# Scaling rows in VectorE's copies, squares on GpSimd, and six matmul pairs inside each GELU cycle

### What does this kernel compute?

```python
xn = layernorm(x)                                   # x: (2, 8192, 1024)
# attention: 16 heads of 64, keys and values from a strided convolution of xn
att = softmax(q @ k.T * scale); out = (att @ v) @ out_w.T + out_b
# feed-forward, d_ff = 4096
def ternary_linear(x, w):
    alpha = mean(abs(w)); w_t = sign(w) * (abs(w) > 0.5 * alpha)
    rms = sqrt(sum(x * x, -1)) / sqrt(d)
    return (x / (rms + 1e-8)) @ w_t.T
y = x + out + ternary_linear(gelu(ternary_linear(xn, w_up)), w_down)
```

### What was edited?

The rows stay unscaled. VectorE takes every up pair out of PSUM and multiplies it with the norm factor of its rows (float32, broadcast over the partitions, two buffers). GpSimd makes the squares and their sums. In a GELU cycle TensorE does the values of the cycle before first, then six up pairs in turn in pW3, pW[0] and pW[1], and then the next two score tiles. The sum over the squares (S) is made when a unit's 16 up pairs are issued, not after 14. The order of work in VectorE's cycle changes, the cycles in which a block's sums are inverted are chosen to miss the up copies, and the first output row tile has a buffer of its own.

```diff
@@ stream, plan
     yield "G", 0
     for s in range(NPR):
-        if s == 14:
-            yield "S", 0
         yield "U", NPR + s
+    yield "S", 0
...
+BURST_BANK = (2, 0, 1, 2, 0, 2)
...
-                for n in range(4 if seq[k][0] == "U" else 1):
+                for n in range(len(BURST_BANK) if seq[k][0] == "U" else 1):
...
-            if kind == "S" and c >= gelu_at[x] + (2 * NSQ + 1 if x < NFU - 1 else NSQ + 2) and c > ...
+            if kind == "S" and c >= gelu_at[x] + 2 * NSQ and c > ...
@@ square_plan
+            c = GELU_AT[u] + k * (SUMS_AT[u] - GELU_AT[u]) // NSQ
+            at.setdefault(c, []).append((u, k))
@@ GpSimd
+        def sum_squares(u, k):
+            e.wait_ge(a_g, 4 * u + k // 2 + 1)
...
+            e.tensor_tensor(sqb(u)[:, :], h, h, ALU.mult).then_inc(g_sq, 1)
+            e.wait_ge(g_sq, (NSQ - 1) * u + k)
+            e.tensor_tensor(hacc[:, :], hacc[:, :], sqb(u)[:, :], ALU.add).then_inc(g_acc, 1)
@@ ScalarE
-        def up_out(q):
...
-            s.activation(pre[:, lo:lo + SLICE], bass.AP(pW3, 0, [[1024, 128], [512, 2], [1, TS]]),
-                         AF.Identity, bias=0.0, scale=1.0).then_inc(a_up, 1)
@@ VectorE
-        def scale_rows(u):
...
-            v.tensor_tensor(rows, rows, bass.AP(bcf, 0, [[TS, 128], [0, NPR], [1, TS]]), ALU.mult).then_inc(v_xf, 1)
...
-            v.tensor_copy(pre[:, lo:lo + SLICE],
-                          bass.AP(pW3, 0, [[1024, 128], [512, 2], [1, TS]])).then_inc(v_up, 1)
+            v.tensor_tensor(bass.AP(pre, PORD[k] * SLICE, [[FG * TS, 128], [TS, 2], [1, TS]]),
+                            bass.AP(pW[UP_BANK[q]], 0, [[1024, 128], [512, 2], [1, TS]]),
+                            bass.AP(bcf[u % 2], 0, [[TS, 128], [0, 2], [1, TS]]), ALU.mult).then_inc(v_up, 1)
...
             for p in pieces(c):
-                if p[0] == "U" and p[3] == NPR and BY_DVE[p[1]]:
+                if p[0] == "U" and p[3] == NPR:
                     up_out(p[1])
@@ TensorE
+                if UP_BANK[q] < 3:
+                    t.wait_ge(a_e, 2 * GELU_AT[u - 1] + UP_BANK[q] + 1)
+                take_banks(UP_BANK[q])
...
         for c in range(NPAIR + 1):
+            if GELU_C.get(c, NFU - 1) < NFU - 1:
+                values(c - 1)
+                for p in pieces(c):
+                    feed_forward(p)
+                scores(2 * c + 2)
+                scores(2 * c + 3)
+                continue
             scores(2 * c + 2)
```

More of the change, by code:

```diff
@@ L120 @@
 HB_TERN = max(TERN_NO[v] for v in TERN_NO if 3 <= VL[v][3] < 7)
-THR0, XF0 = 9, 12
+THR0, XF0 = 9, 15
 def pace():
@@ L153 @@
 VISITS, VISIT_AT, THR_PE = pace()
-UP_AT = [max([XF0 + 1] + [VISIT_AT[v] + 2 for v in TERN_NO if VL[v][1] == 0 and VL[v][2] // 2 == p]) for p in PORD]
+UP_AT = [max([XF0] + [VISIT_AT[v] + 2 for v in TERN_NO if VL[v][1] == 0 and VL[v][2] // 2 == p]) for p in PORD]
 DN_AT = [max(VISIT_AT[v] for v in TERN_NO if VL[v][1] == 1 and VL[v][2] == fc) + 2 for fc in DORD]
@@ L175, in stream @@
         for s in range(NPR):
-            if s == 14:
-                yield "S", u + 1
             yield "U", NPR * (u + 2) + s
+        yield "S", u + 1
     yield "G", NFU - 1
-    for i in range(3):
+    for i in range(4):
         yield "D", 4 * (NFU - 2) + i
     yield "S", NFU - 1
-    for i in range(3, 8):
+    for i in range(4, 8):
         yield "D", 4 * (NFU - 2) + i
+BURST_BANK = (2, 0, 1, 2, 0, 2)
 def plan():
@@ L230, in plan @@
             kind, x = seq[k]
-            if kind == "S" and c >= gelu_at[x] + (2 * NSQ + 1 if x < NFU - 1 else NSQ + 2) and c > max(n for n in gap if gap[n][-1][0] == "D" or x < 7):
+            if kind == "S" and c >= gelu_at[x] + 2 * NSQ and c > max(n for n in gap if gap[n][-1][0] == "D" or x < 7):
                 burst.setdefault(c, []).append((kind, x, 0, 1))
@@ L257 @@
 DN_NO = [sum(not b for b in DN_BURST[:i + 1]) for i in range(4 * NFU)]
-BY_DVE = [any(p[0] == "U" and p[1] == q for c in BURST for p in BURST[c]) for q in range(NPR * NFU)]
-UP_NOS = [1 + sum(BY_DVE[n] == BY_DVE[q] for n in range(q)) for q in range(NPR * NFU)]
+UP_BANK = [3] * (NPR * NFU)
+for _u in range(NFU - 1):
+    for _i, _b in enumerate(BURST_BANK):
+        UP_BANK[NPR * (_u + 1) + _i] = 3 if _b == 2 else _b
+assert all([p[1] for p in BURST[GELU_AT[u]] if p[0] == "U"] == list(range(NPR * (u + 1), NPR * (u + 1) + len(BURST_BANK)))
+           for u in range(NFU - 1))
 def dn_groups(c):
@@ L267, in out_cycle @@
 def out_cycle(blk):
+    ups = set(UP_DONE.values())
     c = CPB * (blk + 1) + 5
-    while c < NPAIR and any(len(dn_groups(k)) for k in range(c - 2, c + 2)):
+    while c < NPAIR and (any(len(dn_groups(k)) for k in range(c - 2, c + 3)) or c + 1 in ups or c in GELU_C):
         c += 1
@@ L281, in square_plan @@
 def square_plan():
-    at, taken = {}, set(OUTC) | {c + 1 for c in OUTC}
+    at = {}
     for u in range(NFU):
-        c = GELU_AT[u] + 1
         for k in range(NSQ):
[L287 to L291, removed]
+            c = GELU_AT[u] + k * (SUMS_AT[u] - GELU_AT[u]) // NSQ
+            at.setdefault(c, []).append((u, k))
     return at
 SQ_C = square_plan()
-XF_AT = [XF0] + [UP_DONE[NPR * u - 1] + 5 for u in range(1, NFU)]
-XF_C = {c: u for u, c in enumerate(XF_AT)}
-XO_LOAD, XO_ADD = {FULL + 1: [0, 1]}, {FULL + 4: [0, 1]}
+XO_LOAD, XO_ADD = {GELU_AT[0] + 12: [0], FULL + 1: [1]}, {SUMS_AT[0] + 4: [0], FULL + 4: [1]}
 for _t in range(2 * NFU - 2):
@@ L364, in build_nc @@
     halo_t = sb("halo_t", [128, G * NOWN], BF16)
-    bcf = sb("bcf", [128, TS], BF16)
+    bcf = [sb(f"bcf{i}", [128, TS], F32) for i in range(2)]
     scope_f = ExitStack()
@@ L404, in build_nc @@
     ring = [sb(f"ring{i}", [128, 2 * D], BF16, scope_r) for i in range(3)]
+    xo0 = sb("xo0", [128, 1024], F32, scope_r)
     scope_r.close()
@@ L470, in build_nc @@
     d_tl, v_cmp, v_tern = sems("d_tl", 16), sem("v_cmp"), sem("v_tern")
-    v_xf, d_xf, d_r1, d_bcf = sem("v_xf"), sem("d_xf"), sem("d_r1"), sem("d_bcf")
+    d_xf, d_r1, d_bcf = sem("d_xf"), sem("d_r1"), sems("d_bcf", 2)
     d_wst, d_ring1, d_ring, v_up = sems("d_wst", 3), sems("d_ring1_", 3), sems("d_ring", 3), sem("v_up")
@@ L475, in build_nc @@
     d_at, d_af = sem("d_at"), sem("d_af")
[L476 to L479, removed]
+    g_fold, g_sq = sem("g_fold"), sem("g_sq")
+    a_dn, v_dn = sem("a_dn"), sem("v_dn")
+    p_up, a_g, g_acc, p_ss, v_ss, a_l2, a_e2, v_rms, v_r2 = (
+        sem(n) for n in ("p_up", "a_g", "g_acc", "p_ss", "v_ss", "a_l2", "a_e2", "v_rms", "v_r2"))
     g_xo, p_dn, v_y, p_out, v_out = (sem(n) for n in ("g_xo", "p_dn", "v_y", "p_out", "v_out"))
@@ L525, in q_cols, with xo_of @@
                 qwT_in[:, lo:hi].rearrange("(g p) c -> p g c", p=128))
+    def xo_of(t):
+        return xo0 if t == 0 else xo[t % 2]
     def sqb(u):
@@ L629, in sp_program @@
             if t == 0:
-                e.wait_ge(v_acc, NSQ * NFU)
+                e.wait_ge(g_acc, NSQ * NFU)
                 e.wait_ge(p_ss, NFU)
@@ L766, in load_rows, with load_scale @@
                             ).then_inc(d_xf, 16)
-            e.dma_start(out=bcf[:, :], in_=bass.AP(r1_sc, u * TS, [[0, 128], [1, TS]])).then_inc(d_bcf, 16)
+        def load_scale(u):
+            if u >= 2:
+                e.wait_ge(v_up, NPR * (u - 1))
+            e.dma_start(out=bcf[u % 2][:, :], in_=bass.AP(r1_sc, u * TS, [[0, 128], [1, TS]])).then_inc(d_bcf[u % 2], 16)
         load_rows(0)
+        e.wait_ge(d_r1, 16)
+        load_scale(0)
+        load_scale(1)
         def xo_load(t):
@@ L774, in xo_load @@
                 e.wait_ge(d_yp[t % 2], 16 * (t // 2))
-            else:
+                if t == 2:
+                    e.wait_ge(v_tern, NTERN)
+            elif t == 1:
                 e.wait_ge(v_tern, NTERN)
-            e.dma_start(out=xo[t % 2][:, :], in_=sub_rows(x_rot, u, SUB[j])).then_inc(d_xo2[t % 2], 16)
+            e.dma_start(out=xo_of(t)[:, :], in_=sub_rows(x_rot, u, SUB[j])).then_inc(d_xo2[t % 2], 16)
         def xo_add(t):
             e.wait_ge(d_xo2[t % 2], 16 * (t // 2 + 1))
-            e.tensor_tensor(xo[t % 2][:, :], xo[t % 2][:, :], obc[:, :], ALU.add).then_inc(g_xo, 1)
+            if t == 0:
+                e.wait_ge(d_ob, 16)
+            e.tensor_tensor(xo_of(t)[:, :], xo_of(t)[:, :], obc[:, :], ALU.add).then_inc(g_xo, 1)
         def part_store(t):
             e.wait_ge(v_y, 2 * t + 2)
-            e.dma_start(out=y_sc[t * 128:(t + 1) * 128, :], in_=xo[t % 2][:, :]).then_inc(d_yp[t % 2], 16)
+            e.dma_start(out=y_sc[t * 128:(t + 1) * 128, :], in_=xo_of(t)[:, :]).then_inc(d_yp[t % 2], 16)
+        def sum_squares(u, k):
+            e.wait_ge(a_g, 4 * u + k // 2 + 1)
+            lo = PORD[2 * k] * SLICE
+            h = h_of[u][:, lo:lo + 1024]
+            if k == 0:
+                if u >= 1:
+                    e.wait_ge(p_ss, u)
+                e.tensor_tensor(hacc[:, :], h, h, ALU.mult).then_inc(g_acc, 1)
+                return
+            e.wait_ge(g_acc, NSQ * u + k)
```

(73 more changed lines are left out.)

11 lines of the change are left out of this document (removed).

### What does the profiler show before the change?

One profiled execution on the slowest core, in us unless ns is written; L12 is line 12 of the kernel. 1 busy time (PEld: TensorE's weight loads), 2 busy tenths in 40 slices (PEclk: granted clock), 3 DMA queues, 4 the chain that ended last, 5 costly groups with the idle time before them and its releaser, 6 DMA issues.

```text
span 1708.8 us, 43529 instructions; the slowest of 8 cores (1690.7 to 1708.8 us)
## 1 busy us (share of the span) xinstructions
PE 1538.2 (90%) x16388; PEld 686.7 (40%) x16428; DVE 908.1 (53%) x1139; ACT 1369.4 (80%) x1560; POOL 264.8 (15%) x392
## 2 busy tenths in 40 slices
PE   4786999996996799698998999999999899899997
PEld 2343554442432344234434534533543443453343
DVE  4547998835887687624433522622633442445333
ACT  3456867746998889699999999999999999999700
POOL 1111111120111112211211021022112102101201
PEclk9898999998999899899999999999999999999999
DMA  9998675497788645613613433342542442335156
GB/s 205 232 193 251 221 234 183 136 287 219 224 282 298 205 156 162 199 57 131 173 60 108 138 99 104 133 108 63 166 122 69 155 133 68 112 102 155 41 199 218
DMA packets 79587, 273.45 MB, mean 160 GB/s; under 512 B 10644, under 2 KB 18836, under 8 KB 77592
## 3 DMA queue, kind: packets, MB, share of 16 engines
q1 hardware_dynamic: 42680, 163.15, 31.0%
q0 software_dynamic: 36704, 107.51, 22.1%
HBM read 217.66 MB, written 53.49 MB: 159 GB/s over the span
## 4 chain that ended last, share of the span: by engine, by line
PE 34%; ACT 32%; issue 11%; DMA 10%; DVE 9%; ACTq 1%; POOL 0%; DVEq 0%; SPq 0%; POOLq 0%
ACT PTW L965 29%; PE pw L1522 8%; PE pw L1452 5%; PE pw L1473 5%; PE pw L1401 4%; DMA xbuf<-x_rot 3%; PE pw L1577 3%; PE pw L1540 3%; PE pw L1389 2%; PE pw L1482 2%; DMA bcf<-r_sc 2%; DMA twb<-wdnT 1%; DMA q_sc<-kst 1%; DVE cacc L1101 1%; DVE stat L1059 1%
## 5 line engine op out<-in xcount | busy, mean ns | idle before, releaser
L965 ACT ACTIVATE PTW<-pw 128x1024 bf16<-128x1024 f32 x1024 | 1012.2, 1028 | 93.6 <-PE pw L1454 67.5
L1452 PE MATMUL pw<-qT,ktg 64*128 64x512 bf16 x1024 | 392.3, 384 | 34.1 <-ACT PTW L965 30.2
L1454 PE MATMUL pw<-qT,ktg 64*128 64x512 bf16 x1024 | 394.0, 385 | 0.0
L1473 PE MATMUL pw<-PTW,vg 128*32 128x512 bf16 x4096 | 318.9, 388 | 5.4 <-DVE rd L1219 5.4
L1522 PE MATMUL pw<-xf,ring 64*128 64x256 bf16 x4096 | 273.2, 274 | 46.3 <-DVE pre L1253 26.9
L1522 PEld LDWEIGHTS pw<-xf,ring 64*128 64x128 bf16 x4096 | 206.2, 95 | 102.6 <-issue 68.2
L1452 PEld LDWEIGHTS pw<-qT,ktg 64*128 64x128 bf16 x1024 | 95.6, 93 | 301.8 <-issue 271.4
L1540 PE MATMUL pw<-wdn_b,hT 64*128 64x512 bf16 x1600 | 206.6, 377 | 10.9 <-DVE twb L1298 10.2
L1482 PE MATMUL pw<-PTW,ones_bf 128*32 128x512 bf16 x2048 | 201.1, 383 | 0.0
L793 POOL DMA_DIRECT2D recs<-rd x128 | 64.6, 511 | 484.8 <-DVE rd L1221 484.6
L1298 DVE SCALAR_TENSOR_TENSOR twb<-pw,r2t,twb 128x512 f32<-128x512 f32 x32 | 24.0, 751 | 215.2 <-PE pw L1540 207.0
(11 more groups left out here) (136 smaller groups left out, 1747.4 us busy)
## 6 DMA issues: line engine op xcount, KB each, us to landing
ring<-wup_sc SPq DMA_DIRECT2D x96, 512.0 KB, 4.0
xbuf<-x_rot SPq DMA_DIRECT2D x14, 2048.0 KB, 10.1
twb<-wdnT SPq DMA_DIRECT2D x28, 512.0 KB, 7.0
twb<-wupP SPq DMA_DIRECT2D x27, 512.0 KB, 6.9
st_a<-wdnT SPq DMA_DIRECT2D x18, 512.0 KB, 9.1
kt_sc<-kst POOLq DMA_DIRECT2D x16, 512.0 KB, 7.8
vp_sc<-vst POOLq DMA_DIRECT2D x16, 512.0 KB, 7.3
hb<-wupP SPq DMA_DIRECT2D x16, 512.0 KB, 12.1
```

What stands on the lines that cost most here:

```text
L965: s.activation(PTW[n % NPT][:, :], pW[n % 2][:, :], AF.Exp, bias=0.0, scale=SCALE).then_inc(a_e, 1)
L1452: t.matmul(pW[n % 2][:, 0:QTS], ktg[0:64, kc * 128:(kc + 1) * 128], qT[g % 2][0:64, col:col + QTS], start=True, stop=True)
L1454: t.matmul(pW[n % 2][:, 512:512 + QTS], ktg[64:128, kc * 128:(kc + 1) * 128], qT[g % 2][64:128, col:col + QTS], start=True, stop=True).the ...
L1473: ins = t.matmul(pNum[quad * 32:quad * 32 + 32, 0:QTS], vg[:, kc * 128 + quad * 32:kc * 128 + quad * 32 + 32], PTW[n % NPT][:, hd * 512:hd ...
```

### How long did it take before?

| what | value |
|---|---|
| time, median of 3 (lowest, highest) | 1792.3 us (1708.37, 1833.5) |
| the profiled execution's own time | 1710.38 us |
| its span (slowest core) | 1708.8 us |
| busy: PE, ACT, DVE, POOL | 1538.2 (90%), 1369.4 (80%), 908.1 (53%), 264.8 us (15%) |
| 440 to 520 us, busy: PE, DVE, ACT | 74.48, 67.22, 79.83 of 80 us |
| 520 to 600 us, busy: PE, DVE, ACT, granted clock | 56.80, 55.20, 63.27 of 80 us, 0.86 |
| 600 to 800 us, busy: PE, DVE, ACT | 177.14, 118.87, 173.52 of 200 us |
| 800 to 1000 us, busy: PE, DVE, ACT, POOL | 193.98, 84.08, 191.32, 32.64 of 200 us |
| 1400 to 1600 us, busy: PE, DVE, ACT | 190.62, 86.89, 190.80 of 200 us |
| 1600 to 1650 us, busy: PE, ACT | 45.97, 16.20 of 50 us |

### Did it help?

The edit cost 1.5% of the run time.

| what | before | after |
|---|---|---|
| time, median of 4 (lowest to highest) | 1751.78 us (1708.37 to 1833.5) | 1755.14 us (1734.89 to 1859.32) |
| ratio after / before, 95% interval | | 1.0153 [1.0124, 1.0182] |
| the profiled execution's own time, span | 1710.38 us, 1708.8 us | 1734.89 us, 1733.4 us |

The medians hold executions in which a whole die ran slower; the ratio leaves those out, and it is what is explained here: the change costs 1.5%, about 26 us. The forecast was 1.5% less.

The account below looks back on a forecast made before the run. The prediction took TensorE to set the cycle. Its terms, 2 + 25 + 7 - 8, gave a gain of about 26 us, from the profiled 1710 us to 1684 us, range 1655 to 1745.

Parts of the forecast that it names:

- TensorE sets the cycle, so relief for ScalarE is worth 0 to 5 us: Cycles beside up pieces: taking 100 copies of 0.59 us off ScalarE hardly shortens them, a gain of 0 to 5 us.
- Three PSUM pairs in turn take away the 1.02 us between pairs: GELU cycles: TensorE's 1.02 us waits for VectorE's copy between pairs, in all 24.8 us, go away.
- Six pairs fill 10.8 us, and what is won is some 25 us of idle time: GELU cycles: six pairs of about 1.8 us run beside a 7.31 us GELU; TensorE's idle time falls some 25 us.
- 28 cycles' slots are freed for the tail: 14 more pairs in GELU cycles free about 28 cycles' slots, which take in down groups that ran alone in the tail.
- VectorE loses squares and scaling, which gives back 5 to 10 us between 520 and 800 us: From 520 to 800 us, where VectorE is busy and the others wait, its lost work may give back 5 to 10 us.
- Late copies and late square sums cost 8 us: Up pairs outside GELU wait for VectorE and square sums for GpSimd: a loss of 8 us.
- The way to a slower kernel: GpSimd slows against VectorE; TensorE waits over 6 us eight times, 80 copies cost 0.5 us: about 1750 us, slower at 0.12.

### Why was the prediction wrong?

The kernel became 1.5% slower because TensorE, which sets the pace, waits for VectorE's copies of the pre-activations. Outside the GELU cycles the copies used to be ScalarE's; now all 128 stand in VectorE's one queue, and there TensorE has a single PSUM pair for them. Part of the work ahead of them in that queue also runs longer beside GpSimd's squares. TensorE's waits for the copies grew from 26.9 to 47.8 us. The 26.9 us lay in the bursts of the GELU cycles, where 1.9 us are left; outside them there were none, and now there are 45.9 us. With the first unit's 16 copies given back to ScalarE the changed kernel took 1.0043 of the kernel before in place of 1.0153. With GpSimd's squares cut to 16 columns it took 0.9940. The kernel before, with the copies alone moved to VectorE, took 1.0271 (46 us more), though 34 us of that loss lay in cycles 166 to 458, where VectorE's own squares and the copies of a block's sums stood ahead of these copies.

- **"TensorE sets the cycle, so relief for ScalarE is worth 0 to 5 us": held.** Beside up pieces 17 exponentials take 18.41 us now, 2.17 us a cycle, with no copy among them; before it was 2.17 us with one. ScalarE's idle time on TensorE doubled from 66.7 to 132.1 us.
- **"Three PSUM pairs in turn take away the 1.02 us between pairs": held.** The first three pairs run in 5.41 us without a gap.
- **"Six pairs fill 10.8 us, and what is won is some 25 us of idle time": failed.** They took 14.6 us in the GELU cycle at 790 us, with a wait of 2.1 us for weights and, behind it, 3.4 us at half clock that cost 1.7 us. The ring of weights holds three pairs, and each load of 512 KB, with about 4 us from issue to landing in the median and 5.3 us here, is issued only when a pair has been read. In all 15.0 us of waits for weights stand against the 26.9 us of waits for copies in the bursts that were to go. With the loads of the fourth to sixth pair cut to 64 columns the six took 10.65 us, and the kernel fell from 1.0153 to 1.0092. The row of loads and their landing time stood on the page before; the sum looked at where results go and not at where weights come from.
- **"28 cycles' slots are freed for the tail": held.** The tail shortened by 25.9 us. But as TensorE's work only moved, this was never a gain of its own. A burst of four pairs in place of six measured 1.0195 against 1.0153, with intervals that overlap.
- **"VectorE loses squares and scaling, which gives back 5 to 10 us between 520 and 800 us": failed, in sign.** Cycles 90 to 166 of the 512, about 580 to 780 us, grew by 5.6 us, and cycles 12 to 90 ahead of them, where the first unit's up pairs run, by 12.4 us. The total load of VectorE fell by 62 us, but what counts is how long a 0.69 us copy stands behind other work, and in the first unit TensorE waited 1.6 to 3.9 us for each of nine copies. Giving these copies to ScalarE took 18.7 us off cycles 12 to 90 (median of the cores).
- **"Late copies and late square sums cost 8 us": the term that was mis-sized, and the main miss.** The late copies outside the bursts cost TensorE 45.9 us of waits, 19.1 of them in the first unit and 18.0 in the second, and the waits for the square sums 6.7 us. TensorE also stood longer at half clock (83.3 us in place of 58.2).
- **What was left out: GpSimd's operations hold up VectorE's.** A tensor_scalar of 0.49 us took up to 2.39 us, a ternary combine of 1.29 us up to 3.19 us. In the second unit six such operations stood ahead of one copy and took 14.8 us in place of 6.1, and TensorE waited 9.4 us. The sum asked whether GpSimd had the time for the squares, and it had; it did not ask what they do to the queue that TensorE waits for. With these squares nearly gone cycles 92 to 122 fell from 80.0 to 58.6 us.
- **The way to a slower kernel** that the prediction gave, with 1750 us, named late copies, late square sums and GpSimd slowed by VectorE, and had the mechanism in part: here it was VectorE that was slowed. Its own terms, eight waits of 6 us and 80 copies at 0.5 us, come to 88 us, which is about 1764 us and not 1750. It was given a chance of 0.12, as if the copies were late evenly; 37 of the 47.8 us of waits for them lie in the two units where VectorE also makes the ternary weights.

The effects do not add up: the first unit's copies (19 us), the squares (36 us) and the loads (10 us) make 65 us for a loss of 26 us. The kernel before bears the squares too, on VectorE, and squares on VectorE cost as much as on GpSimd (putting them back there measured 1.0215). The change also won most of the waits in the bursts and, net, 8.9 us of waits on the rows (14.7 before, 5.8 after). How the 36 us divide between GpSimd holding up VectorE, the late sums and the clock is settled in part only. The waits for copies past the first unit fell by 24.6 us and those for the sums by 6.7, and the time at half clock fell by 30 us (medians of the cores). Reckoned by the GELU cycle at 790 us, where 3.4 us at half clock cost 1.7 us, the clock's part is an estimate of 15 us at most; these shares overlap.

Also open is why the first unit's copies cost 18.7 us in the changed kernel but 7.2 us where only the copies were moved. The change also starts these pairs three cycles later and orders VectorE's cycle differently, and neither was tried alone. The first unit's net loss is 12.4 us and not 18.7; a wait of 9.5 us on its scaled rows, which is gone, may account for the difference, but this was not tried alone either.

### What carries over to other kernels?

When the engine that sets the pace waits for a small operation through a single buffer, give it to the engine that will reach it soonest, not to the one with the most idle time: here an engine at 53% busy was a worse place than one at 80%. Before work moves to GpSimd beside a busy VectorE, look which of VectorE's operations grow longer beside GpSimd's and stand ahead of something urgent. Here those whose inputs were tiles in SBUF did, the reciprocals excepted, and the copy with its large input in PSUM did not. Before a burst gets longer, count the buffers on its input side as well as on its output side.

### What did the runs show of the hardware?

A VectorE operation that is held up by GpSimd shows no idle time: it is only longer, 0.49 us against up to 2.39 us for the same instruction, so busy time hides the loss. Copies that read PSUM and one SBUF operand were not slowed at all (0.69 us in 72 cases beside GpSimd), nor were reciprocals (1.70 and 1.74 us).

Many of the longer waits in an otherwise full TensorE were followed by stretches at 1.2 GHz (granted clock 0.50), but not all. On core 0 from 760 to 1600 us the kernel before had no such stretch, with a wait of 2.9 us and many of 1.0 us. The changed kernel had nine, 31 us in all: eight began within 1.5 us of the end of a wait of 1.1 to 3.0 us on weights, on a copy or on a sum of squares, and one behind a wait of 2.9 us on a down group's result. A wait of 2.2 us at 1093 us was followed by none.
